# A twelve-stage decoder: exponentials per head on ScalarE, wide softmaxes normalized before the turn, heads' products on tiles of TensorE, new order lists

## The chip, the cores and the metric

One Trainium2 chip, all eight cores running the same program. Each core takes four of the 32 batch units; nothing passes between cores. The metric is the device time in microseconds of the slowest core. Differences in it are given against the kernel before.

## The reference, cut to what matters

The input x is [32, 128 tokens, 128]. Four layers follow each other, each of a self-attention, a cross-attention to a context of 77 rows, and an MLP; after every one of the twelve, `x = layernorm(x + f(x))`. The kernel's stages carry the layer and the kind: l0a, l0x, l0f, ... l3f. The parts the change touches most:

```python
# l0x, l2x: 16 heads of 8; softmax over 77 context rows (l2x adds a bias per head, row and column)
attn = softmax(einsum('bnhd,bmhd->bhnm', q * scale, k) + bias);  x = einsum('bhnm,bmhd->bnhd', attn, v)
# l1a: 16 heads of 64, window of 32 tokens, ternary weights   # l1x: 16 heads of 64, 77 context rows, gated
attn = softmax(q @ k.T * 64**-0.5 [+ window]);  out = (attn @ v).reshape(128, 1024) @ w_out.T
# l3a: 16 heads of 64, causal linear attention: relu + 1e-3, no softmax
# l3x, twice, 8 heads of 16: features' softmaxes, not tokens'
A = einsum('bhsd,bhse->bhde', softmax(K / 2), V);  Bm = einsum('bhsd,bhde->bhse', softmax(Q / 2 [+ mask]), A)
y = ln(y + Bm.reshape(b, w, h * dd) @ Wo.T)   # a raw reshape: 8 tokens of one head make one row
# l1f, l3f: activations rounded to 8 bits per token, ternary weights
xq = clip(round(x * 127 / max|x|), -128, 127) / scale;  out = xq @ ternary(w).T
```

## The kernel before

Everything is resident: x lies in SBUF as [128 tokens, 4 units, 128], each weight is loaded once, and each stage's buffers take the place of older ones. Most arithmetic is fp32; TensorE makes an fp32 matmul in two passes, which the trace lists as two records, while a transpose is one. The units are worked on in two lanes (p = 0 or 1), each with four of the eight PSUM banks. "Grouped" stages (l0a, l0f, l2a, l2f) take a lane's two units side by side, l1f, l3x and l3f have all four units in flight, the others (l0x, l1a, l1x, l2x, l3a) take unit after unit in each lane.

**Order.** A stage's work on each engine is written as a generator per lane or unit (`Stage.on`, L244), cut into steps by `yield`. `ORDER` (L129) is a table of four long lists of step names; `Core.run` (L112) takes the steps of all generators in that order and so writes one in-order instruction stream per engine. An engine that waits for a semaphore in one step holds every later step of its list. SyncE (`sync_program`, L2323) issues the first loads in sequence, then waits for each stage to be done on all four engines, clears its semaphores, and issues the loads of the stage two later, whose buffers take its place. `first_loads` (L2310) gives the sequence at the start: ident and x, l0a's weights, the columns, bias rows and constants, the context, masks and wide rows, l0x's weights, then what the ternary weights and l1a need. `first_steps` (L2347) on VectorE waits for the bias rows, casts the identity and splits the rows into bf16 parts (`split_rows`, L2362); `more_constants` (L2380) is one step.

**Small heads** (`small_head_attention`, L474; l0x and l2x). Scores of 16 heads lie in three chunks of banks (6, 6 and 4 heads of 77 columns). VectorE takes the maximum and subtracts it (L731), ScalarE exponentiates a chunk at a time (L693), TensorE turns each head's weights, and multiplies each with a v of 128 columns that is zero outside the head's 8 (L622): 16 matmuls add up in one bank. Normalization follows on VectorE.

**Wide heads** (`wide_head_attention`, L1002; l1a, l1x, and l3a without a softmax). q and k are projected in eight blocks of 128 rows, two heads a block. The operand of the scores is copied to a padded buffer of twice the columns, zero where the other head's rows are (GpSimd clears it at L1062), so that eight matmuls on 128 rows (L1123) give two heads each. In l1a a bf16 matmul adds the window (L1127). Maximum (L1316) and subtraction (L1318) on VectorE, exponential (L1232) on ScalarE, a turn per head on TensorE, a copy, then 16 matmuls with the turned weights stationary and v of 65 columns moving, the last column ones (L1150). VectorE divides the outputs by the 65th column (L1332, L1334); TensorE turns the result back in eight transposes (L1158), and eight matmuls give the output.

**Ternary weights** (`ternary_weights`, L1412). VectorE rounds l1a's 24 blocks of q, k and v and the output matrix, clips, and scales every block's rows by their mean (L1461); TensorE turns them.

**Norms** (`Norm`, L1530). VectorE gets the moments and adds EPS (L1552), GpSimd raises to the power -1/2 (L1568), VectorE centres and scales (L1557, L1563, L1574). **Quantizers** (`TokenQuant`, L1579): maximum, reciprocal, rounding by adding ROUND (L1598), then `integers` (L1602) subtracts ROUND into bf16, and TensorE turns that; the factor `f` is a product on VectorE (L1700, L2231).

**l3x** (`FactorHeads`, L1860, in `factor_transformer`, L1986). Each of the two attentions has its q and k softmax in operations of their own on VectorE (L1937 to L1966). The product with the factors is copied by ScalarE (L1932), then spread to 1,024 columns by a product with a mask (L1974; on GpSimd for units 0 and 2, on VectorE for 1 and 3, by `SPREAD_ON`), after which eight matmuls (L1911) make the output. Three residual sums (L2113) and the last (L2149) are on VectorE.

## Time and profile before

| what | value |
|---|---|
| median of 3 runs | 586.38 us (585.97 to 586.54) |
| profiled execution, span of the slowest core | 557.8 us |
| the execution's own time beside the span | the profile gives the span alone; it is set beside the median of the runs |
| PE busy | 443.1 us (79%), 2872 records |
| PEld busy | 376.8 us (68%) |
| DVE busy | 392.4 us (70%), 1148 |
| ACT busy | 202.2 us (36%), 448 |
| POOL busy | 128.3 us (23%), 141 |

PE is TensorE's matmuls, PEld its weight loads (which may lie beside matmuls), DVE VectorE, ACT ScalarE, POOL GpSimd, SP SyncE. A busy share is an average over twelve stages with different limits, so the page's totals alone tell little. A row of a group gives the line, engine and operation, output<-input by the program's names, shapes, count, the busy sum in us and the mean in ns, and the engine's idle time just before, with what ended it.

### The profile page before, as it was taken

How to read it: one execution, taken by the hardware profiler on the slowest of the kernel's cores; microseconds unless marked ns; L12 is line 12 of the kernel's file. 1: busy time of each engine (PE TensorE's matmuls, PEld its weight loads, DVE VectorE, ACT ScalarE, POOL GpSimd, SP SyncE). 2: the span in 40 equal slices, each digit the busy share in tenths (PEclk: the TensorE clock that was granted, in tenths of full speed). 3: DMA queues.
4: the chain of work that ended last, by engine and by line, in shares of the span. 5: the costliest groups of instructions: out<-in, count | busy, mean ns of one | idle time of the engine just before them, and what ended most of it. 6: DMA issues, size and time to landing. Idle time of an engine off the chain costs nothing.

```text
span 557.8 us, 8214 instructions; the slowest of 8 cores (553.8 to 557.8 us)
## 1 busy us (share of the span) xinstructions
PE 443.1 (79%) x2872; PEld 376.8 (68%) x2872; DVE 392.4 (70%) x1148; ACT 202.2 (36%) x448; POOL 128.3 (23%) x141
## 2 busy tenths in 40 slices
PE   4267976969999999996257699889999997768632
PEld 3135776857997889996146488779889987657411
DVE  3999983765629546487977669555685566897897
ACT  2215245437455445463132144642211213221421
POOL 5314012564000000011355121120000000353311
PEclk9999996989999999989556789999999998897955
DMA  7600011003000010000060060030050000000000
GB/s 174 199 1 2 0 26 62 0 2 150 1 1 1 2 72 1 0 1 2 7 212 2 0 226 1 2 152 0 1 144 3 0 1 2 1 1 0 2 0 19
DMA packets 10127, 20.54 MB, mean 37 GB/s; under 512 B 2502, under 2 KB 6278, under 8 KB 9574
## 3 DMA queue, kind: packets, MB, share of 16 engines
q1 hardware_dynamic: 10086, 20.01, 11.3%
q8 instruction: 23, 0.38, 0.3%
q14 instruction: 18, 0.15, 0.1%
HBM read 19.75 MB, written 0.26 MB: 36 GB/s over the span
## 4 chain that ended last, share of the span: by engine, by line
PE 53%; DVE 25%; issue 11%; ACT 4%; DMA 3%; POOL 2%; SPq 1%; POOLq 1%; DVEq 0%; ACTq 0%
PE bank L1150 7%; PE bank L1123 6%; PE bank L1094 4%; PE bank L1104 4%; PE bank L856 3%; PE bank L1114 3%; PE bank L1168 3%; PE bank L1139 3%; PE bank L844 3%; PE bank L845 3%; PE bank L1911 2%; PE bank L593 1%; PE bank L622 1%; PE bank L606 1%; PE bank L1158 1%
## 5 line engine op out<-in xcount | busy, mean ns | idle before, releaser
L938 DVE TENSOR_TENSOR l2f_h<-l2f_sg,bank 128x256 f32<-128x256 f32 x32 | 13.2, 419 | 20.4 <-ACT l2f_sg L889 16.4
L1911 PE MATMUL bank<-l3x_w_l3x_wo,l3x_lt 128*128 128x128 f32 x128 | 20.1, 325 | 4.2 <-DVE l3x_lt L1974 3.1
L1911 PEld LDWEIGHTS bank<-l3x_w_l3x_wo,l3x_lt 128*128 128x128 f32 x128 | 19.3, 239 | 5.0 <-DVE l3x_lt L1974 3.5
L856 PEld LDWEIGHTS bank<-l2f_w_l2f_w,l2f_h 128*128 128x128 f32 x128 | 16.9, 191 | 7.1 <-DVE l2f_h L938 5.6
L889 ACT ACTIVATE l2f_sg<-bank 128x256 f32<-128x256 f32 x32 | 12.1, 384 | 25.9 <-PE bank L845 25.9
L856 PE MATMUL bank<-l2f_w_l2f_w,l2f_h 128*128 128x128 f32 x128 | 18.1, 279 | 4.3 <-DVE l2f_h L938 4.3
L844 PE MATMUL bank<-l2f_xT,l2f_w_l2f_w 128*128 128x256 f32 x64 | 19.2, 382 | 0.0
L845 PE MATMUL bank<-l2f_xT,l2f_w_l2f_w 128*128 128x256 f32 x64 | 19.0, 379 | 0.0
L1568 POOL TENSOR_TENSOR l1x_n_rstd<-l1x_n_ve,w_const 128x1 f32<-128x1 f32 x8 | 4.7, 582 | 58.4 <-DVE l1x_n_ve L1552 58.4
L309 PE MATMUL bank<-w_ident,w_x 128*128 128x128 f32 x16 | 4.3, 392 | 16.5 <-DMA w_x<-in_x 6.2
L1568 POOL TENSOR_TENSOR l3a_n_rstd<-l3a_n_ve,w_const 128x1 f32<-128x1 f32 x4 | 2.2, 553 | 62.9 <-DVE l3a_n_ve L1552 62.9
L1123 PE MATMUL bank<-l1a_kT,l1a_qT 128*128 128x256 f32 x64 | 16.6, 381 | 0.0
L1568 POOL TENSOR_TENSOR l1a_n_rstd<-l1a_n_ve,w_const 128x1 f32<-128x1 f32 x8 | 4.4, 551 | 52.9 <-DVE l1a_n_ve L1552 52.9
L1316 DVE TENSOR_REDUCE l1a_top<-bank 128x4 f32<-128x512 f32 x16 | 10.9, 681 | 8.0 <-PE bank L1127 8.0
L622 PE MATMUL bank<-l2x_eT,l2x_v 96*128 96x128 f32 x128 | 16.0, 275 | 0.0
L622 PE MATMUL bank<-l0x_eT,l0x_v 96*128 96x128 f32 x128 | 15.9, 275 | 0.0
L622 PEld LDWEIGHTS bank<-l2x_eT,l2x_v 96*128 96x128 f32 x128 | 15.4, 192 | 0.7 <-issue 0.4
L1322 DVE TENSOR_TENSOR l3a_w<-bank,w_const 128x512 f32<-128x512 f32 x16 | 10.8, 688 | 6.7 <-PE bank L1123 6.6
L523 POOL TENSOR_TENSOR l0x_kspread<-l0x_kT,w_const 128x1232 f32<-128x1232 f32 x4 | 10.2, 2553 | 22.4 <-ACT l0x_kT L674 22.4
L622 PEld LDWEIGHTS bank<-l0x_eT,l0x_v 96*128 96x128 f32 x128 | 15.2, 193 | 0.0
L1568 POOL TENSOR_TENSOR l3x_n_rstd<-l3x_n_ve,w_const 128x1 f32<-128x1 f32 x12 | 10.0, 835 | 22.3 <-DVE l3x_n_ve L1552 22.3
L593 PE MATMUL bank<-l0x_kspread,l0x_q 128*128 128x462 f32 (+1 forms) x24 | 12.7, 617 | 3.0 <-DVE l0x_q L750 3.0
(531 smaller groups left out, 1393.2 us busy)
## 6 DMA issues: line engine op xcount, KB each, us to landing
l2x_fb<-in_fside SPq DMA_DIRECT2D x4, 616.0 KB, 8.3
l2f_w_l2f_w<-in_l2f_w SPq DMA_DIRECT2D x1, 2048.0 KB, 8.9
w_l1a_qkv<-in_l1a_qkv SPq DMA_DIRECT2D x1, 1536.0 KB, 9.6
l1x_w_l1x_wkv<-in_l1x_wkv SPq DMA_DIRECT2D x1, 1024.0 KB, 7.8
l2f_w_l2f_w<-in_l2f_w SPq DMA_DIRECT2D x1, 1024.0 KB, 12.4
l3x_w_l3x_wo<-in_l3x_wo SPq DMA_DIRECT2D x2, 512.0 KB, 4.1
l1f_w_l1f_wide<-in_l1f_wide SPq DMA_DIRECT2D x1, 960.0 KB, 5.2
w_l1a_out<-in_l1a_out SPq DMA_DIRECT2D x1, 512.0 KB, 10.8
```

Of the source, the lines that this page charges most:

```text
L593: last = pe.matmul(out, q[:, p, :], kspread[:, p, h0:h1, :], start=True, stop=not masked)
L622: last = pe.matmul(bank[p][PV][:, 0:T], v[:, p, h * D:(h + 1) * D], eT[:, p, h, :], start=(h == 0), stop=(h == HEADS - 1))
L844: pe.matmul(pg(c, p)[0:m, :], wg, res.xT[:, p, :], start=True, stop=True)
L845: pe.matmul(pu(c, p)[0:m, :], wu, res.xT[:, p, :], start=True, stop=True).then_inc(hidden_done[p], 1)
L856: last = pe.matmul(ybank(y, p)[:, b * D:(b + 1) * D], h[:, p, c % buffers, b * T:(b + 1) * T], w, start=(k == 0 and b == 0), stop=(k == le ...
L1094: last = pe.matmul(bank[p][Q[half]][:, (c % 4) * T:(c % 4 + 1) * T], wq[:, c * 128:(c + 1) * 128], xT[:, p, :], start=True, stop=True)
L1104: last = pe.matmul(bank[p][KB[half]][:, (c % 4) * K:(c % 4 + 1) * K], wk[:, c * 128:(c + 1) * 128], src, start=True, stop=True)
L1114: pe.matmul(bank[p][V[half]][0:K, :], src, wv[:, half * 512:(half + 1) * 512], start=True, stop=True).then_inc(v_done, 1)
L1123: last = pe.matmul(bank[p][c][:, at * K:(at + 2) * K], whole[:, p, f, :], padded[:, p, f, :, :].rearrange("p a k -> p (a k)"), start=(at = ...
L1150: last = pe.matmul(bank[p][OB[c]][:, (h - h0) * (HD + 1):(h - h0 + 1) * (HD + 1)], w[:, p, h, :], v[:, p, h, :], start=True, stop=True)
L1568: pool.tensor_tensor(self.rstd[:, p, :], self.ve[:, p, :], self.core.mhalf[:, 0:self.g], ALU.pow).then_inc(self.rstd_ready, 1)
L1911: last = pe.matmul(self.area(t, 0), self.lt[:, t, r * T:(r + 1) * T], self.wo[:, r, :], start=(r == 0), stop=(r == self.R - 1))
```

## The change

1. **Exponentials.** In the four softmax stages the maximum is taken with a minus sign, and ScalarE does one activation per head with that column as its bias; VectorE's subtraction goes.
2. **Wide softmaxes (l1a, l1x)** are normalized before they are turned: per chunk a sum, a reciprocal and a product on VectorE. v is now the stationary operand (64 columns) and the turned weights move, so that the output comes already turned, two heads of a pair on rows 0-63 and 64-127. The turning of the heads and the division of the outputs go.
3. **Small heads' values** go in column tiles of 32: four matmuls of each of four tiles add up, tile after tile in turn; v shrinks from 2,176 to 640 columns.
4. **Scores in l1a and l3a** are 16 matmuls on 64 rows each, 128 columns, alternately on the upper and lower rows and into two banks; the padded buffer and its clearing go there, and its copies are 8 of 512 columns instead of 16 half-height ones.
5. **Ternary weights**: q, k, v blocks are no longer scaled; the scales of q and k go into ScalarE's copy of q, those of v into ScalarE's copies of the turned output matrix, in blocks of 128 columns; -ROUND is a bias in ScalarE's copies of the turned q, k and v.
6. **Norms and quantizers**: EPS and the factors `f` are added or multiplied on GpSimd; `integers` goes, fp32 values are turned and -ROUND is a bias of the copy.
7. **l3x**: q's and k's softmax are joined (256 columns), the mask is added by TensorE, the product with the factors is two matmuls of 256 columns whose halves VectorE transposes in blocks of 32x32 (two operations of 128x256), the output is two matmuls, and the residuals are added by a matmul with the identity; the last by GpSimd's `xb`.
8. **Loads**: SyncE's queue has ident, x and the weights of l0a and l0x, then the late ones; ScalarE's queue starts with the columns, one bias row, the context, constants, the other rows, masks and wide rows. `more_constants` is several steps.
9. **New order lists** on all four engines.

```diff
@@ small_head_attention
-                for h in range(4 * c, 4 * c + 4):
-                    last = pe.matmul(bank[p][PV][:, 0:T], v[:, p, h * D:(h + 1) * D], eT[:, p, h, :],
-                                     start=(h == 0), stop=(h == HEADS - 1))
+                for i in range(4):
+                    at = (4 * i + c) * (TILE + hd) - c * hd
+                    last = pe.matmul(bank[p][PV][TILE * i:TILE * (i + 1), 0:T], v[:, p, at:at + TILE], eT[:, p, 4 * c + i, :],
+                                     start=(c == 0), stop=(c == 3))
@@
-                act.activation(e[:, p, h0:h1, :], e[:, p, h0:h1, :], ACT.Exp).then_inc(exped, 1)
+                for h in range(h0, h1):
+                    src = e[:, p, h, :] if biased else bank[p][SCORE_BANK[c]][:, (h - h0) * S2:(h - h0 + 1) * S2]
+                    last = act.activation(e[:, p, h, :], src, ACT.Exp, bias=top[:, p, h:h + 1])
@@
-                dve.tensor_tensor(e[:, p, h0:h1, :], src, top[:, p, h0:h1].unsqueeze(2).to_broadcast([P, h1 - h0, S2]),
-                                  ALU.subtract).then_inc(shifted, 1)
@@ wide_head_attention, scores of l1a and l3a
+                for f in range(4 * half, 4 * half + 4):
+                    at = f % 4
+                    for a in range(2):
+                        rows = slice(HD * a, HD * a + HD)
+                        last[a] = pe.matmul(bank[p][2 * half + a][:, at * K:(at + 1) * K], whole[rows, p, f, :],
+                                            padded[rows, p, f, :], start=(at == 0), stop=(kind != "window"),
...
@@ wide_head_attention, values
+                for h in range(8 * half, 8 * half + 8):
+                    rows, at = slice(HD * (h % 2), HD * (h % 2) + HD), h % 8 // 2
+                    last = pe.matmul(bank[p][PV[half]][rows, at * T:(at + 1) * T], v[:, p, h, :], w[:, p, place[h], :],
+                                     start=True, stop=True)
...
@@ wide_head_attention, on VectorE
+        def normalize_weights(t):
+            for c, (h0, h1) in enumerate(CHUNKS):
...
+                dve.tensor_reduce(sums[:, p, h0:h1], e[:, p, h0:h1, :], AX.X, ALU.add).then_inc(summed, 1)
...
+                dve.reciprocal(rinv[:, p, h0:h1], sums[:, p, h0:h1]).then_inc(inverted, 1)
...
+                dve.tensor_tensor(e[:, p, h0:h1, :], e[:, p, h0:h1, :],
+                                  rinv[:, p, h0:h1].unsqueeze(2).to_broadcast([P, h1 - h0, K]), ALU.mult).then_inc(e_ready, 1)
@@ Norm
-        dve.tensor_scalar(self.ve[:, p, :], self.mv[:, p, :, 1], EPS, None, ALU.add).then_inc(self.eps_added, 1)
@@
+        pool.tensor_scalar(self.ve[:, p, :], self.mv[:, p, :, 1], EPS, None, ALU.add).then_inc(self.eps_added, 1)
@@ FactorHeads
+        for u in range(2):
+            last = pe.matmul(self.wide(t, u), self.qT[:, t, 4 * u:4 * u + 4, :].rearrange("p r a -> p (r a)"),
+                             self.am[:, t, :, :].rearrange("p h d -> p (h d)"), start=True, stop=True)
@@
-        for r in range(self.R):
-            last = pe.matmul(self.area(t, 0), self.lt[:, t, r * T:(r + 1) * T], self.wo[:, r, :],
-                             start=(r == 0), stop=(r == self.R - 1))
+        pe.matmul(self.area(t, 0), self.core.ident, before, start=True, stop=False)
+        for u in range(2):
+            last = pe.matmul(self.area(t, 0), self.rows[:, t, u, 0, :], self.wo[:, u, :], start=False, stop=(u == 1))
@@
+        for u in range(2):
+            last = dve.transpose(self.rows[:, t, u, :, :].rearrange("p x (h a) -> p h x a", h=self.H), self.wide(t, u))
@@ build
+            for tile, dram, group in beside:
+                act.dma_start(tile, dram).then_inc(core.loaded[group][0], 16)
```

## Rows read from the trace of the kernel before

**Rows 1.** The page's first line: the span and its cores
```profile
span 557.8 us, 8214 instructions; the slowest of 8 cores (553.8 to 557.8 us)
```

**Rows 2.** Busy time by stage: length, PE, PEld, DVE, ACT, POOL, clock, DMA, GB/s
```profile
0.00:37.00 37.00, 12.49 (x47) 8.88 (x47) 26.96 (x79) 7.61 (x20) 15.48 (x18) 1.00 0.51 140
37.00:84.70 47.70, 39.06 (x256) 30.97 (x256) 43.83 (x110) 17.67 (x42) 10.66 (x12) 1.00 0.06 13
84.70:121.40 36.70, 28.70 (x163) 24.57 (x164) 22.94 (x100) 16.46 (x28) 17.14 (x20) 0.85 0.05 18
121.40:196.80 75.40, 74.14 (x529) 65.64 (x529) 42.43 (x101) 41.21 (x75) 14.67 (x14) 0.98 0.08 29
196.80:269.70 72.90, 64.83 (x506) 58.91 (x505) 47.00 (x131) 35.47 (x74) 7.45 (x12) 0.96 0.04 14
269.70:298.40 28.70, 14.02 (x72) 10.50 (x69) 21.71 (x76) 7.19 (x15) 13.10 (x15) 0.56 0.34 106
298.40:319.40 21.00, 14.85 (x61) 11.20 (x61) 14.74 (x36) 5.04 (x16) 6.78 (x6) 0.66 0.01 2
319.40:364.00 44.60, 40.39 (x268) 34.50 (x269) 32.74 (x85) 22.03 (x48) 9.31 (x12) 0.93 0.19 72
364.00:408.00 44.00, 42.08 (x268) 38.35 (x268) 24.64 (x91) 14.10 (x33) 5.00 (x4) 1.00 0.13 49
408.00:475.00 67.00, 63.44 (x436) 56.38 (x434) 45.10 (x108) 14.80 (x36) 2.73 (x5) 0.97 0.11 31
475.00:538.70 63.70, 41.74 (x242) 33.55 (x242) 54.96 (x184) 15.85 (x57) 23.50 (x20) 0.82 0.00 1
538.70:557.80 19.10, 7.35 (x39) 3.40 (x38) 15.31 (x53) 4.79 (x9) 2.52 (x4) 0.50 0.05 14
```

**Rows 3.** The chain that ended last, in order of time: start, length, what
```profile
143.72 3.52 PE bank L1150 x32
...
148.99 0.87 PE bank L1158 x8
...
423.31 3.51 PE bank L1123 x16
```

**Rows 4.** Groups of instructions by form: VectorE's shift and ScalarE's exponential in l1a
```profile
L1318 DVE TENSOR_TENSOR l1a_e<-bank,l1a_top 128x512 f32<-128x512 f32 x16 | 11.1, 691 | 0.6
...
L1232 ACT ACTIVATE l1a_e<-l1a_e 128x512 f32<-128x512 f32 x16 | 10.1, 631 | 12.2 <-DVE l1a_e L1318 12.2
```

**Rows 5.** Timeline of ScalarE, 19 to 20 us: two biased copies
```profile
19.14 0.54 ACT L674 ACTIVATE l0x_kT<-bank,w_cols 128x77 f32<-128x77 f32 x2
```

**Rows 6.** Timeline of VectorE: start, length, what [idle before it]
```profile
10.23 0.23 DVE L2358 CAST ident<-w_ident 128x128 f16<-128x128 f32 x1 [8.34 <-DMA w_rows<-in_rows]
...
59.84 2.04 DVE L1461 TENSOR_SCALAR w_l1a_qkv<-w_l1a_qkv,row_scale 128x128 f32<-128x128 f32 x10
```

**Rows 7.** Group by form: TensorE's turning of x at a grouped stage's start
```profile
L309 PE MATMUL bank<-w_ident,w_x 128*128 128x128 f32 x16 | 4.3, 392 | 16.5 <-DMA w_x<-in_x 6.2 <-DMA l0f_w_l0f_sd<-in_l0f_sd 5.6 <-DMA l2a_w_l2a_wo<-in_l2a_wo 4.3
```

**Rows 8.** VectorE by line in l1f: EPS added, integers taken (ns min/median/max)
```profile
L1552 DVE TENSOR_SCALAR l1f_n_ve<-l1f_n_mv x12: 153/154/155, 239.1 to 297.1; 128x1 f32<-128x1 f32 x12
...
L1602 DVE TENSOR_SCALAR l1f_q_q<-l1f_q_t x8: 226/328/428, 249.8 to 288.3; 128x128 bf16<-128x128 f32 x4, 128x512 bf16<-128x512 f32 x4
```

**Rows 9.** Timeline of VectorE in l2f
```profile
368.04 0.42 DVE L938 TENSOR_TENSOR l2f_h<-l2f_sg,bank 128x256 f32<-128x256 f32 x1 [4.06 <-POOL l3a_v L1066]
```

**Rows 10.** Groups by form, l3x: spread on VectorE, output matmuls on TensorE
```profile
L1974 DVE TENSOR_TENSOR l3x_lt<-l3x_bT,w_const 128x1024 f32<-128x1024 f32 x4 | 10.2, 2549 | 0.3 <-ACT l3x_bT L1932 0.3
...
L1911 PE MATMUL bank<-l3x_w_l3x_wo,l3x_lt 128*128 128x128 f32 x128 | 20.1, 325 | 4.2 <-DVE l3x_lt L1974 3.1 <-POOL l3x_lt L1974 1.0
```

**Rows 11.** Timelines of VectorE and GpSimd in l3x, 495 to 500 us
```profile
495.53 0.59 POOL L1568 TENSOR_TENSOR l3x_n_rstd<-l3x_n_ve,w_const 128x1 f32<-128x1 f32 x1 [0.38 <-DVE l3x_n_ve L1552]
...
497.23 2.44 POOL L1974 TENSOR_TENSOR l3x_lt<-l3x_bT,w_const 128x1024 f32<-128x1024 f32 x1 [1.11 <-ACT l3x_bT L1932]
...
497.38 2.44 DVE L1563 SCALAR_TENSOR_TENSOR l3x_y<-l3x_s,l3x_n_rstd,l3x_w_l3x_wide 128x128 f32<-128x128 f32 x1
```

More of the change, by code:

```diff
@@ L1131, in weigh @@
[L1131 to L1141 removed]
+            if cross:
+                for c, (h0, h1) in enumerate(CHUNKS):
+                    for f in range(h0 // 2, h1 // 2):
+                        at = 2 * f - h0
+                        last = pe.matmul(bank[p][c][:, at * K:(at + 2) * K], whole[:, p, f, :],
+                                         padded[:, p, f, :, :].rearrange("p a k -> p (a k)"), start=(at == 0),
+                                         stop=True, skip_group_check=True)
+                    last.then_inc(scores_done, 1)
+                return
@@ new lines, in scores @@
+            for half in range(2):
+                last = [None, None]
+                for f in range(4 * half, 4 * half + 4):
[4 more added lines that the diff above has]
+                                            padded[rows, p, f, :], start=(at == 0), stop=(kind != "window"),
+                                            skip_group_check=True)
+                for a in range(2):
+                    if kind == "window":
+                        last[a] = pe.matmul(bank[p][2 * half + a][:, :], core.identb[:, :],
+                                            core.bandb[:, :].unsqueeze(1).to_broadcast([P, 4, T]),
+                                            start=False, stop=True, skip_group_check=True)
+                    last[a].then_inc(scores_done, 1)
@@ L1211, in projected @@
                     act.wait_ge(q_done, count(t, 2, half))
+                    if kind == "window":
+                        for c in range(4 * half, 4 * half + 4):
+                            last = act.activation(whole[:, p, c, :], bank[p][Q[half]][:, (c % 4) * T:(c % 4 + 1) * T],
+                                                  ACT.Copy, scale=core.score_scale[:, c:c + 1])
+                        last.then_inc(q_ready, 1)
+                        continue
                     act.activation(whole[:, p, 4 * half:4 * half + 4, :].rearrange("p c t -> p (c t)"), bank[p][Q[half]][:, :],
@@ L1240, in weights, with values @@
                 yield
+        def values(t):
+            if t >= LANES:
+                act.wait_ge(y_done, count(t - LANES))
+            for half in range(2):
+                if half:
+                    yield
+                act.wait_ge(o_done, count(t, 2, half))
+                act.activation(oT[:, p, 4 * half:4 * half + 4, :].rearrange("p c t -> p (c t)"), bank[p][PV[half]][:, :],
+                               ACT.Copy).then_inc(oT_ready, 1)
         def turned_heads(t):
@@ L1271, in _ @@
             yield
-            turned_heads(t)
+            if soft:
+                yield from values(t)
+            else:
+                turned_heads(t)
             if exists(t + LANES):
@@ L2024, in _ @@
         core.wait_load(pool, "const")
-        for k, m in enumerate((m1, m2)):
-            if SPREAD_ON[t] == "gpsimd":
-                yield
-                m.spread_heads(pool, t)
+        core.wait_load(pool, "l3x")
+        st.x_ready(pool, t)
+        pool.tensor_tensor(xb[:, t], core.x[:, t:t + 1, :], w["b3x"].unsqueeze(1), ALU.add).then_inc(xb_ready, 1)
+        for k in range(2):
             yield
@@ L2355, in first_steps @@
     dve.memset(core.ones_sq[:, :], 1.0)
+    dve.memset(core.less_round[:, :], -ROUND)
     core.wait_load(dve, "first")
@@ L2358, in first_steps @@
     dve.tensor_copy(core.ident16[:, :], core.ident)
-    split_rows(core, dve, slice(0, 1), 1, core.first_filled)
+    for _ in split_rows(core, dve, slice(0, 1), 1, core.first_filled):
+        pass
 def split_rows(core, dve, at, n, done):
@@ L2488, in build @@
     more_constants(core)
-    loads = first_loads(core)
+    loads, beside = first_loads(core)
     with nc.Block() as block:
```

565 lines of the change are left out of this document (295 added, 270 removed).

## The prediction, made before the changed kernel was built or timed

> **What bounds the kernel now.** I read the page's first line, then a table of busy time by stage, then the chain of waits, then single timelines. The profiled execution spans 557.8 us on its slowest core, and its eight cores lie within 4 us [rows 1]; the median of the runs, 586.4 us, is 28.6 us more, which lies around the span. I take those 28.6 us as unchanged and work against the span. The table [rows 2] is to be read as twelve stages in sequence with different limits. TensorE is full in l1a (74.1 busy of 75.4 us), l1x (64.8 of 72.9), l2x (40.4 of 44.6), l2f (42.1 of 44.0) and l3a (63.4 of 67.0); VectorE leads in l0a, l0x (27.0 + 43.8 of 84.7 us) and l3x (55.0 of 63.7); l0f, l1f, l2a and l3f are chains of waits with no full engine. So what the change saves counts only where it falls on a stage's own engine. The chain [rows 3] shows the unit price on TensorE: a head's weighting is 32 passes (16 fp32 matmuls, two passes each) in 3.52 us, 0.11 us a pass; the wide scores are 16 passes of 256 columns in 3.51 us; the turning of the heads costs 0.87 us a unit.
>
> **Column and row tiles.** The weighting of values keeps its 32 passes a unit but spreads them over two tiles (l1a, l1x) or four (l0x, l2x). The trace has no tiled pass; bounds: nothing gained, up to all tiles at once (halved or quartered). I take half for all four stages, since the two passes of one fp32 matmul stay on one tile and only neighbours can overlap: 4 units x 3.52 / 2 = 7.0 us of TensorE a stage. The 64-row scores go from 16 passes of 256 columns to 32 of 128 on two row halves: bounds 0 and half; I take half, 7.0 us each in l1a and l3a. The turning goes in l1a and l1x, 4 x 0.87 = 3.5 us each. TensorE's busy time becomes 56.6 in l1a (74.1 - 17.5), 54.3 in l1x, 33.4 in l2x, 56.4 in l3a.
>
> **What fills the stage then.** A slimmer TensorE waits more for its partners, so I lower its filled share from 0.93-0.98 to 0.89: l1a 63.6 us (**-11.8**), l1x 61.0 (**-11.9**), l2x 0.88 of 38.0 (**-6.6**), l3a 63.4 (**-3.6**).
>
> **Exponentials per head.** VectorE loses the shift, 0.69 us per 512 columns [rows 4]. ScalarE now issues 16 operations a unit instead of 3 or 4: 0.27 us for 77 columns (two biased copies took 0.54 [rows 5]); with 0.63 for 512 [rows 4] the slope gives 0.31 for 128. In l1a 64 x 0.31 = 20 us replace 10.1, so ScalarE goes from 41.2 to 51; in the 77-column stages it gains about 10 us: l0x 27, l1x 45, l2x 32. Each stays below TensorE or VectorE [rows 2], so I cost it at nothing; if TensorE shrinks more than I take, it is next in l2x. Normalizing before the turn adds to VectorE a sum and a product of 0.69 and a reciprocal per chunk: l1a at most 42.4 - 11.1 + 22.2 + 3 = 57 us, less about 8 since the products over the head outputs leave. That is close under TensorE's 56.6 and is the rival below.
>
> **l0a and l0x.** The first cast on VectorE waits 8.34 us for the bias rows' load until 10.23 [rows 6]. The change puts x, ident and the first stages' weights on SP's queue, and the rest as eight issues on ScalarE's, with only one row ahead; I take 5 us. The shift was 4 units x 1232 columns = 6.7 us; the 24 row-scale products of the ternary weights go (ten took 2.04 [rows 6]): 4.9 us. VectorE is the bound here, so 16.6, of which l0x's longer exponentials return some: **-14**. The eight issues stand ahead of ScalarE's first copy, which waits for x anyway; ScalarE is busy 7.6 of those 37 us [rows 2]. Without that cover they would cost l0a up to a few us.
>
> **l0f.** At grouped starts TensorE waited 5.6 us for the expert weights' load and 4.3 for l2a's [rows 7]; with the late loads on a shorter SP queue and earlier releases: **-5** and 2 of the 4.3.
>
> **l1f, l2a.** The integer step of the quantizers (0.23 + 0.43 us a unit) and 12 EPS additions of 0.154 leave VectorE [rows 8], 4.5 us, the factors about 1 more; I take 4 on the path, with those 2: **-6**. l3f has the same steps fewer: **-1.5**. The fp32 transposes and the -ROUND at ScalarE's eviction take the place of like operations.
>
> **l2f.** One product waited 4.06 us on GpSimd's filling of l3a's padded buffers [rows 9]. That fill goes with the padding: **-4.1**; late next would be TensorE, 42.1 of 44.
>
> **l3x.** VectorE's four spreads (10.2 us) go, and of 64 output matmuls (128 passes, 20.1 us) 16 stay [rows 10]. The joined softmax halves the number of its operations, the residual moves to TensorE, EPS to GpSimd, and 16 block transposes of 128x256 come in. They are shown nowhere: bounds 0.42 us (the elementwise 128x256 of [rows 9]) and 2.55 (the 128x1024 of [rows 10]); I take 0.42, the same columns, 6.7 us in all. VectorE's 46 instructions a unit become about 31. While GpSimd spread for 2.44 us, a VectorE product of 128x128, started 0.15 us later, also took 2.44 [rows 11]; four such collisions go, some 4 us after overlap. In sum 55.0 falls to about 38, and a chain of waits lies above: **-15**.
>
> The Trainium skill (SBUF — State Buffer, "Who interferes with whom") says that the port pair shared by VectorE and GpSimd is an exclusive lock; the pair of 2.44 us rows agrees. By it the new product e x 1/sum, which reads SBUF twice, could be held by GpSimd's steps.
>
> **EPS on GpSimd.** VectorE's 0.154 us leaves, and an operation and a hop go in ahead of the power on GpSimd (the power took 0.59 [rows 11]). Bounds a norm: -0.15 (hidden) to +0.6; queued behind it are only its own next steps. Taken 0.3 on each of 12 stage ends: **+3.5**. The factors and l3x's operand for the last residual hide on GpSimd, which is busy 23.5 of 63.7 us in l3x, some 10 of them four spreads like the one of 2.44 that go [rows 2, 11]. The new orders I cost by the fill of 0.89 alone; they let l0a's last VectorE step and l2a's stand earlier in VectorE's list, the former at place 46 of 592 instead of 72 of 572.
>
> **Sum.** -14 -5 -11.8 -11.9 -6 -6.6 -4.1 -3.6 -15 -1.5 +3.5 = -76.0: span 481.8, time **510.5 us**.
>
> **Rivals.** *A, tiles don't overlap.* Passes stay at 0.11, TensorE is 70.6 in l1a and unchanged in l2x and l3a. For it: fp32 passes on one tile are already back to back. The terms lose 10.7 (l1a), 5 (l1x), 6.6, 3.6 and 5 (l0x): 76 - 31 = 45, time 541. *B, another partner takes TensorE's place.* VectorE with normalization (up to 57 us in l1a), longer exponentials and the lane's own chain hold the fill at 0.80: l1a 70.8, l1x 67.9, l2x 41.8 us, l0x 5 worse: saving 53, time 533. For it: VectorE and TensorE would stand within a few us of each other; against it: two lanes interleave, and l1a now reaches 0.98. *C, slower.* A tiled pass loses the overlap with its weight load. Today loads are hidden: l1a has 65.6 us of loads and 74.1 of passes within 75.4 [rows 2]. A pass at 0.22 instead of 0.11, over 4 x 4 x 32 + 2 x 4 x 32 = 768 tiled passes, adds 84 us to A: 625. It decides from a pitch of 0.17 us on (541 + 0.06 x 768 = 587). Against it: a tile's load is no longer than a full one, and full ones hide now.
>
> The Trainium skill (TensorE: Matmul & The Clock Gate, "The mechanism") says that a weight load overlaps running matmuls only when its row group differs. The trace's full-height loads hide in one row group, which speaks against a strict reading; by the strict one column tiles, which share their rows, would cost a half-width load and a pass each, an estimate of 0.16 us, and 512 such passes give about 567. The page TensorEngine Tiling (Array Packing), "Key Properties", adds that a change of tiling mode drains TensorE; by it a little would be added where tiled and full passes alternate.
>
> *D, the change does less than it says:* new orders put a step behind a late one and eat the rest; it would look like B at 560 or so.
>
> **Chances and range.** Forecast 0.50, A 0.20, B 0.20, C 0.05, D 0.05. Low end: four tiles at once in l0x and l2x (-7), fill 0.95 in l1a, l1x, l3a (-12), EPS hidden (-4): 488. High end: A (541), EPS at 0.6 (+4) and block transposes at one microsecond rather than 0.42 partly hidden (+4): 549; the transposes at 2.55 alone would give 510.5 + 34 = 544, inside it. Differences below 0.2% are what a measurement can't tell from none. Faster 0.92, within 0.2% 0.02, slower 0.06: C, 0.05, and the 0.01 of D that lies beyond its figure; the 0.02 is D too.
>
> **What the changed profile would show.** Right: weighting of 32 passes in about 1.8 us a unit, l1a's and l3a's scores in 1.8; no turning rows in l1a and l1x; TensorE busy near 57 in l1a; the first cast on VectorE at 5 to 6 us; ScalarE's exponentials at 0.27 and 0.31; no 2.5 us operations in l3x; transposes near 0.42. A shows as 3.5 us for the 32 passes, B as idle time of TensorE ahead of the turn, ended by VectorE's product or ScalarE, C as over 5 us for the 32.
>
> TensorE's granted clock is 0.95 or more in the attention stages; if the idler TensorE falls to the lower level of 1.2 GHz, as in l1f (0.56 [rows 2]), passes double there, which would make the prediction wrong upward.

## The result, and the profile after

The changed kernel took 467.59 us (median of 4 runs, 465.09 to 469.53), the kernel before 586.17 (584.42 to 586.54): a ratio of 0.7954 (0.7903 to 0.8005). That is faster, and outside the range of 488 to 549. The 584 to 587 us of the kernel before are taken as a slower state of the chip, in which a later run of it at 586 us had a core of 584 us at a lower granted clock; the other times given here are medians of runs outside it. On the chip where both were run again (e5) the kernels stand at 559.56 and 470.58 us, a ratio of 0.8403 (0.8347 to 0.8460), and that is the size explained below: 89 us, where 76 were forecast. The span went from 557.8 [rows 1] to 467.5, with some 2 us beside it (469.53 for the profiled execution).

Busy time by stage of the changed kernel, the columns as in [rows 2]; a stage ends where VectorE has written x for its last unit.

```profile
0.00:30.90 30.90, 13.46 (x52) 8.89 (x52) 20.43 (x64) 8.13 (x24) 12.70 (x19) 0.83 0.57 168
30.90:71.90 41.00, 33.53 (x261) 23.21 (x262) 32.98 (x88) 27.45 (x96) 11.04 (x17) 0.83 0.13 30
71.90:103.40 31.50, 27.64 (x176) 22.95 (x177) 24.05 (x96) 16.91 (x39) 4.42 (x10) 0.95 0.01 2
103.40:166.00 62.60, 59.02 (x555) 48.09 (x554) 46.84 (x101) 45.39 (x136) 24.53 (x31) 1.00 0.10 35
166.00:228.30 62.30, 54.24 (x464) 45.25 (x463) 47.58 (x126) 45.03 (x126) 17.16 (x35) 1.00 0.05 17
228.30:250.70 22.40, 12.91 (x60) 10.34 (x60) 17.82 (x46) 6.35 (x12) 12.09 (x22) 0.58 0.48 136
250.70:265.60 14.90, 11.44 (x63) 8.84 (x60) 8.95 (x29) 4.21 (x15) 6.77 (x7) 0.84 0.01 2
265.60:303.70 38.10, 32.31 (x248) 21.21 (x249) 24.51 (x59) 28.55 (x94) 10.60 (x17) 0.86 0.26 84
303.70:351.40 47.70, 47.22 (x288) 42.85 (x288) 28.31 (x107) 17.84 (x40) 2.04 (x5) 0.97 0.13 45
351.40:410.70 59.30, 57.48 (x508) 51.22 (x506) 35.57 (x85) 14.19 (x32) 6.85 (x14) 1.00 0.08 22
410.70:450.90 40.20, 30.33 (x182) 22.54 (x182) 33.96 (x123) 13.10 (x43) 14.02 (x35) 0.94 0.00 1
450.90:467.50 16.60, 9.43 (x41) 4.58 (x41) 13.06 (x42) 5.96 (x11) 4.99 (x14) 0.60 0.05 16
```

Set against [rows 2], with the forecast beside it:

| stage | before | after | change | forecast |
|---|---|---|---|---|
| l0a, l0x | 84.7 | 71.9 | -12.8 | -14 |
| l0f | 36.7 | 31.5 | -5.2 | -5 |
| l1a | 75.4 | 62.6 | -12.8 | -11.8 |
| l1x | 72.9 | 62.3 | -10.6 | -11.9 |
| l1f, l2a | 49.7 | 37.3 | -12.4 | -6 |
| l2x | 44.6 | 38.1 | -6.5 | -6.6 |
| l2f, l3a | 111.0 | 107.0 | -4.0 | -7.7 |
| l3x | 63.7 | 40.2 | -23.5 | -15 |
| l3f | 19.1 | 16.6 | -2.5 | -1.5 |

The terms for norms (+3.5) lie inside the stages. Seven of the nine rows came within 4 us. A sum that agrees is no proof of its reasons, and some of these reasons fell.

Two cautions for this table. The cores differ in l2x although they run the same instructions: five take about 34.0 us there, two 38, and the slowest core, which the table shows, is one of the two. The row of core 6 for l2x, to be set against the 38.10 above:

```profile
264.30:298.30 34.00, 27.87 (x249) 18.19 (x250) 24.39 (x59) 28.45 (x94) 10.61 (x17) 1.00 0.30 94
```

The granted clock is 1.00 there and 0.86 on the slowest core, so 4 us of this stage go with the clock. And work can cross a boundary. These are the instructions of l2f that write or read its turned x, in the stretch of l2x, in the kernel before and in the changed one (length, PE, PEld, ACT, then as above):

```profile
319.40:364.00 44.60, 4.49 (x20) 3.25 (x20) 0.38 (x1) 0.93 0.19 72
```

```profile
265.60:303.70 38.10, 1.64 (x8) 1.50 (x9) 0.38 (x1) 0.86 0.26 84
```

Some 3 us of l2f's TensorE work ran inside l2x before and no longer do, which flatters l2x and burdens l2f.

TensorE's timeline of the changed kernel: start, length, what, with the number of passes.

```profile
120.59 1.97 PE L1187 MATMUL bank<-l1a_w,l1a_v 128*64 128x128 f32 x32
...
137.16 1.09 PE L1187 MATMUL bank<-l1a_w,l1a_v 128*64 128x128 f32 x16
138.19 0.33 PE L1109 MATMUL bank<-w_ident,l1a_xn 128*128 128x128 f32 x1
...
274.60 0.43 PE L632 MATMUL bank<-l2x_eT,l2x_v 96*32 96x128 f32 x8
...
298.94 0.64 PE L632 MATMUL bank<-l2x_eT,l2x_v 96*32 96x128 f32 x16
...
355.96 2.06 PE L1160 MATMUL bank<-l3a_kT,l3a_qT 64*128 64x128 f32 x32 [0.26 <-issue]
```

The same view of the kernel before:

```profile
143.55 3.68 PE L1150 MATMUL bank<-l1a_v,l1a_w 128*128 128x65 f32 x32
147.07 1.92 PE L1139 MATMUL bank<-w_ident,l1a_e 128*128 128x128 f32 x16
...
334.27 1.06 PE L622 MATMUL bank<-l2x_eT,l2x_v 96*128 96x128 f32 x8
...
343.88 1.95 PE L622 MATMUL bank<-l2x_eT,l2x_v 96*128 96x128 f32 x16
...
423.14 3.67 PE L1123 MATMUL bank<-l3a_kT,l3a_qT 128*128 128x256 f32 x16
```

A length in this view runs to the end of the last record, and a record lasts 0.27 us or more while the next starts after 0.11; so a length is compared only with lengths of the same view. A unit's 32 passes went from 3.68 to 1.97 us on two column tiles (with 65 moving columns before and 128 now); 16 passes went from 1.95 to 0.64 on four, and 8 from 1.06 to 0.43. The scores of a unit in l3a went from 3.67 to 2.06.

Groups of the changed kernel by form: the block transposes of l3x, and ScalarE's exponentials per head.

```profile
L2051 DVE STREAM_TRANSPOSE l3x_rows<-bank 128x256 f32<-128x256 f32 x14 | 5.3, 424 | 0.1
...
L1295 ACT ACTIVATE l1a_e<-bank,l1a_top 128x128 f32<-128x128 f32 x64 | 18.1, 423 | 4.7 <-DVE l1a_top L1390 4.7
...
L705 ACT ACTIVATE l2x_e<-l2x_e,l2x_top 128x77 f32<-128x77 f32 x64 | 16.7, 349 | 1.8 <-DVE l2x_top L742 1.7
```

The transpose costs 0.42 us as taken. The exponentials overlap each other: 64 of them are 18.1 us of busy time, 0.28 each, though one lasts 0.42; those of 77 columns are 0.26.

### The profile page after: what moved, and what is told of

Same layout as the page of the kernel before. It is cut to its first block, busy times and chain, and to the rows that moved or that the text cites. A ratio compares the mean times of both kernels' runs of the same rounds, so it can differ in the third digit from the quotient of the medians.

```text
span 467.5 us, 8369 instructions; the slowest of 8 cores (460.0 to 467.5 us)
## 1 busy us (share of the span) xinstructions
PE 389.0 (83%) x2884; PEld 310.0 (66%) x2884; DVE 334.1 (71%) x955; ACT 233.1 (50%) x660; POOL 127.2 (27%) x223
## 4 chain that ended last, share of the span: by engine, by line
PE 58%; DVE 20%; ACT 11%; issue 5%; DMA 2%; POOL 1%; POOLq 1%; ACTq 1%; DVEq 1%; SPq 0%
PE bank L866 5%; PE bank L854 4%; PE bank L855 4%; PE bank L1129 4%; PE bank L1119 4%; PE bank L1216 4%; PE bank L1139 4%; PE bank L615 3%; PE bank L1160 3%; PE bank L1199 3%; PE bank L602 3%; ACT l1a_e L1295 2%; PE bank L632 2%; DMA w_rows<-in_rows 2%; PE bank L1177 2%
## 5 line engine op out<-in xcount | busy, mean ns | idle before, releaser
L899 ACT ACTIVATE l2f_sg<-bank 128x256 f32<-128x256 f32 x32 | 11.6, 382 | 25.7 <-PE bank L855 25.7
L948 DVE TENSOR_TENSOR l2f_h<-l2f_sg,bank 128x256 f32<-128x256 f32 x32 | 12.8, 418 | 15.0 <-ACT l2f_sg L899 14.8
L1295 ACT ACTIVATE l1a_e<-bank,l1a_top 128x128 f32<-128x128 f32 x64 | 18.1, 423 | 4.7 <-DVE l1a_top L1390 4.7
L705 ACT ACTIVATE l2x_e<-l2x_e,l2x_top 128x77 f32<-128x77 f32 x64 | 16.7, 349 | 1.8 <-DVE l2x_top L742 1.7
L1295 ACT ACTIVATE l1x_e<-bank,l1x_top 128x77 f32<-128x77 f32 x64 | 15.1, 365 | 3.0 <-DVE l1x_top L1390 3.0
L705 ACT ACTIVATE l0x_e<-bank,l0x_top 128x77 f32<-128x77 f32 x64 | 14.6, 357 | 2.9 <-DVE l0x_top L742 2.8
L1199 PEld LDWEIGHTS bank<-l3a_v,l3a_w 128*128 128x128 f32 x128 | 14.7, 192 | 0.5 <-issue 0.5
L1199 PE MATMUL bank<-l3a_v,l3a_w 128*128 128x65 f32 x128 | 14.8, 274 | 0.0
L532 POOL TENSOR_TENSOR l2x_kspread<-l2x_kT,w_const 128x1232 f32<-128x1232 f32 x4 | 9.0, 2258 | 19.4 <-ACT l2x_kT L684 19.4
L855 PEld LDWEIGHTS bank<-l2f_xT,l2f_w_l2f_w 128*128 128x128 f32 x64 | 12.6, 196 | 1.8
L615 PE MATMUL bank<-w_ident,l0x_e 128*77 128x128 f32 x64 | 11.1, 333 | 2.6 <-ACT l0x_e L705 2.6
L1656 POOL TENSOR_SCALAR l1x_n_ve<-l1x_n_mv 128x1 f32<-128x1 f32 x8 | 2.1, 266 | 39.8 <-DVE l1x_n_mv L1639 39.6
L1302 ACT ACTIVATE l1a_w<-bank 128x512 f32<-128x512 f32 x16 | 9.3, 638 | 7.2 <-PE bank L1177 7.2
```

The source lines that it names most:

```text
L532: pool.tensor_tensor(kspread[:, p], kT[:, p, :].unsqueeze(1).to_broadcast([P, HEADS, S2]), core.mask_h8.unsqueeze(2).to_broadcast([P, HEAD ...
L615: last = pe.transpose(bank[p][c][0:S2, j * T:(j + 1) * T], e[:, p, 4 * j + c, :], core.ident)
L705: last = act.activation(e[:, p, h, :], src, ACT.Exp, bias=top[:, p, h:h + 1])
L855: pe.matmul(pu(c, p)[0:m, :], wu, res.xT[:, p, :], start=True, stop=True).then_inc(hidden_done[p], 1)
L1199: last = pe.matmul(bank[p][OB[c]][:, (h - h0) * (HD + 1):(h - h0 + 1) * (HD + 1)], w[:, p, place[h], :], v[:, p, h, :], start=True, stop=True)
L1295: last = act.activation(e[:, p, h, :], scores_in(p, c)[:, h - h0, :], ACT.Exp, bias=top[:, p, h:h + 1])
```

## The experiments

The changed kernel (467.6 to 470.6 us) is the base of e1 to e4, e9, e10 and e13 to e16, the kernel before that of e6 to e8 (559.6), e11 and e12 (561.3 on their chip). e9 to e16 ran on other chips than the changed kernel did, beside the kernel before (561 to 563 there); those built on the changed kernel are compared by their ratio to it, which for the changed kernel is 0.8403. Where one number is given for a stage, it sets the slowest core of a run against the slowest core of its base. Each ran in at least three rounds.

**e5, both kernels once more.** No edit.

> The changed kernel once more, on the same chip as the kernel before and the next runs. If what was put down as 28.6 us around the span of the kernel before belonged to disturbed runs, both kernels show 2 us around their spans here, and the ratio is near 467.5 / 559.6 = 0.835; if the change really took 26 us outside the span, the ratio is near 0.80.

Measured: ratio 0.8403; the ten runs of the kernel before lie at 557.9 to 561.8, with spans of the slowest core of 556 to 560, always some 2 us less. The 28.6 us that the prediction put around the span were no part of the kernel.

**e1, column tiles one after the other.**

```diff
-                for h in range(8 * half, 8 * half + 8):
+                for h in [8 * half + 2 * k + a for a in range(2) for k in range(4)]:
...
-                    at = (4 * i + c) * (TILE + hd) - c * hd
-                    last = pe.matmul(bank[p][PV][TILE * i:TILE * (i + 1), 0:T], v[:, p, at:at + TILE], eT[:, p, 4 * c + i, :],
-                                     start=(c == 0), stop=(c == 3))
+                    at = (4 * c + i) * (TILE + hd) - i * hd
+                    last = pe.matmul(bank[p][PV][TILE * c:TILE * (c + 1), 0:T], v[:, p, at:at + TILE], eT[:, p, 4 * c + i, :],
+                                     start=(i == 0), stop=(i == 3))
```

> The changed kernel, with the matmuls of the values in another order: in all four softmax stages those of one column tile follow each other, where they took the tiles in turn. Nothing is added or left out. Theory: tiles overlap only when the neighbour is on another tile, so each of the 32 passes of a unit goes from 0.055-0.06 us back to 0.11, 16 units x 1.6 us = 26 us more of TensorE, of which most lies on the path: 18 to 26 us slower than the changed kernel. Rival (a pass is shorter because its tile is narrower, whatever its neighbour): pitch unchanged, within 2 us of the changed kernel.

Measured: 484.3 us, 14 to 17 slower. TensorE's timeline of e1:

```profile
138.00 1.58 PE L1187 MATMUL bank<-l1a_w,l1a_v 128*64 128x128 f32 x16
...
283.06 1.06 PE L632 MATMUL bank<-l2x_eT,l2x_v 96*32 96x128 f32 x8
```

Against 1.09 and 0.43 above: the overlap is real, and comes from having another tile near. The narrower tile gives nothing by itself: eight passes on one tile of 32 columns take 1.06 us here, as long as the eight on the full array in the kernel before. The 16 in l1a are eight on one tile and then eight on the other; they take 1.58 and not the 1.92 of 0.27 + 15 x 0.11, so some three passes of the second tile run beside the last ones of the first. The edit also turns the heads in another order, at the same number of operations. The stages answer very differently: l2x grew by 7.1, which is what its TensorE got (16 passes in 1.53 us instead of 0.64, eight times), l0x by 6 to 8, l1x by 1.8, l1a by 0.6, though l1a's TensorE also got some 4 us more.

**e2, row halves one after the other.** The loop over the two halves goes outside that over the four blocks.

> The changed kernel, with the 64-row score matmuls of l1a and l3a in another order: four on the upper rows, then four on the lower, where they alternated. Theory: overlap needs the other row half next: 32 passes go from 2.25 us a unit to 3.5, 8 units x 1.25 = 10 us, 7 to 10 slower than the changed kernel. Rival (a 64-row pass is cheaper by itself): no difference.

Measured: 479.8 us; a unit of scores in l3a takes 2.82 instead of 2.06 us (3.5 expected; here too some passes of the other half run beside the last of one); l1a 66.8 (+4.2), l3a 62.4 (+3.0), on all cores. The rest of the growth lies in stages that the edit does not touch, and is spread between cores (spans of 465.5 to 479.4). Overlap of rows is real too.

**e7, column tiles alone, on the kernel before** (l0x and l2x; v of 640 columns, tiles in turn).

> The kernel before with one part of the change: in l0x and l2x the products with v in four column tiles taken in turn. TensorE loses some 10 us in each. Theory (l2x is TensorE's, l0x is VectorE's): l2x shorter by 5 to 8, l0x by 0 to 3, the time by 5 to 11. Rival (the chain of max, shift, exponential and turn sets the pace of both): under 3 us in all.

Measured: 562.3 us, ratio 1.004 (1.0002 to 1.0077): nothing gained. Busy time in l2x of e7:

```profile
320.60:365.50 44.90, 35.73 (x267) 25.47 (x268) 32.88 (x86) 22.64 (x49) 9.30 (x12) 0.86 0.19 71
```

TensorE's busy time fell from 40.39 [rows 2] to 35.73 and the stage stayed at 44.9. So even with 4.7 us less of it, the stage was no shorter: the 0.91 busy TensorE alone did not hold l2x. But 16 passes in 0.64 instead of 1.95 us, eight times, are 10 us less, and half of that came back: the granted clock of the stage fell from 0.93 to 0.86 (on seven of eight cores; 0.83 on the other), and the stage now changes 22 times between full and tiled passes. What the tiles would give at an unchanged clock no run shows.

**e11, exponentials per head alone, on the kernel before.** The edit reached l0x and l2x only, not l1a and l1x as its expectation says.

```diff
-                act.activation(e[:, p, h0:h1, :], e[:, p, h0:h1, :], ACT.Exp).then_inc(exped, 1)
+                for h in range(h0, h1):
+                    src = e[:, p, h, :] if biased else bank[p][SCORE_BANK[c]][:, (h - h0) * S2:(h - h0 + 1) * S2]
+                    last = act.activation(e[:, p, h, :], src, ACT.Exp, bias=top[:, p, h:h + 1])
+                last.then_inc(exped, 1)
```

> The kernel before with one part of the change: the maximum taken negated, one exponential per head on ScalarE with it as bias, no shift on VectorE, in l0x, l2x, l1a and l1x. Theory (the chain through VectorE sets the pace of l0x and l2x, TensorE that of l1a): l0x shorter by 4 to 7, l2x by 3 to 7, l1a and l1x by 0 to 3 each, in all 8 to 16. Rival (ScalarE's 16 operations in a row lengthen the chain as much as the shift did): within 3 of the kernel before.

Measured: 573.0 us, **slower** by 2.1% (1.6 to 2.7), neither theory nor rival: l0x 52.7 (+5.4), l2x 53.2 (+8.6). That is the slowest core, and part of it is the clock. The row of l2x on a core where the clock stayed as before, and on the slowest:

```profile
316.40:366.40 50.00, 40.49 (x267) 34.34 (x268) 28.03 (x76) 29.92 (x89) 9.30 (x12) 0.93 0.17 64
```

```profile
321.40:374.50 53.10, 43.46 (x267) 37.45 (x268) 28.10 (x76) 30.41 (x89) 9.29 (x12) 0.87 0.17 60
```

At 0.93 l2x is 5.4 us longer than before; in l0x the cores with 0.96 are only 0.7 longer. The chain of e11 in l2x, and TensorE's waits there, the second fence from e11 and the third from the kernel before (waiting instruction <- what ended it: us in total, times, longest):

```profile
341.13 4.02 ACT l2x_e L695 x16
```

```profile
PE bank L606 <- ACT l2x_e L695: 9.9, 4, 3.4
```

```profile
PE bank L606 <- ACT l2x_e L693: 4.8, 2, 3.8
```

Sixteen exponentials in a row hold ScalarE for 4.0 us, and under the old lists TensorE stands behind them: 9.9 us instead of 4.8 (9.8 on the cores at 0.93 too). In the changed kernel the same wait is 1.9 us; that the lists do this, and not the tiles beside them, is argued, as no run has the new lists with the old operations.

**e12, both on the kernel before.**

> The kernel before with both: exponentials per head (all four softmax stages) and column tiles in l0x and l2x. The tiles alone gave nothing. Theory (either limit alone holds l2x, so the two together give more than the sum): l2x shorter by 3 to 5 more than with the exponentials alone. Rival (the lane's chain holds it in any case): the same as with the exponentials alone within 1 us.

Measured: 566.9 us, ratio 1.0104, 6 us less than e11; l0x 47.7 and l2x 51.2, so the tiles now give up to 5.0 and 2.0 us, which alone gave none. In l2x that is less than the theory's 3 to 5 and more than the rival's 1; the edit, too, reached l0x and l2x only. Under the old lists the pair is still a loss.

**e3, the shift back on VectorE in all four softmax stages of the changed kernel.**

> The changed kernel with VectorE's subtraction of the maximum put back and one exponential a chunk on ScalarE, in l0x, l2x, l1a and l1x; the rest as changed. VectorE gets 6.7 + 6.7 + 11 + 7 = 31 us more, ScalarE about 30 less. Theory (VectorE is a limit in l0x and close to one in l1a and l1x with the normalization): 12 to 20 us slower than the changed kernel, l0x by 5 or more. Rival (TensorE bounds all but l0x): 4 to 8 slower.

Measured: 498.1 us, 28 to 30 slower, more than either expected. Busy time in l1a of e3, on the slowest core and on the one with the highest clock there:

```profile
105.00:179.20 74.20, 63.71 (x553) 51.82 (x551) 57.12 (x118) 38.14 (x87) 24.32 (x31) 0.93 0.10 29
```

```profile
104.30:175.50 71.20, 60.74 (x555) 48.90 (x554) 57.27 (x117) 38.48 (x88) 24.34 (x31) 0.98 0.09 31
```

l1a grew by 11.6 us on the first and by 8.6 on the second, where VectorE got 10.4, though VectorE is 0.77 to 0.80 busy there; the other 3 us go with the clock, 0.93 instead of 0.98. l1x grew by 8.7 (6.4 on the least), l2x by 4.0 (7.6 on cores that had 34.0), l0x by some 2. With the normalization on VectorE before the turn, that engine's work lies on the way from scores to TensorE.

**e4 and e6, the order lists sorted by stage,** of the changed kernel and of the kernel before. Nothing else is edited.

> The changed kernel with its order lists sorted by stage: each engine does all steps of a stage before any of the next, within a stage in the new lists' order; VectorE's constants and the ternary steps stay where they stood. Theory: the new lists' mixing of neighbouring stages is what gave l1f with l2a 12.5 us where 6 were forecast, and part of l3x: 15 to 30 us slower than the changed kernel. Rival (the gain there is fewer operations): under 5 us slower.

> The kernel before with its own order lists sorted by stage, as was done with the changed kernel (which grew by 102 us, to 569). Theory (the operations alone are what the change saves, and both sets of lists hide about the same): the kernel before grows by 80 to 110 us, to 640 to 670. Rival (the new lists hide far more than the old ones): it grows by 60 or less, to at most 620, and the operations alone are worth 50 or less.

Measured: e4 569.2 us (+99 to +102), far more than either expectation; e6 640.3 (+81, 1.1443 of the kernel before), as its theory had it. Busy time in l1f and l2a, of e6 first, then of e4:

```profile
291.00:330.60 39.60, 9.19 (x45) 4.80 (x46) 33.68 (x112) 7.57 (x14) 10.10 (x16) 0.50 0.24 77
330.60:362.20 31.60, 18.41 (x81) 14.21 (x79) 11.53 (x34) 5.30 (x12) 3.48 (x4) 0.55 0.00 1
```

```profile
258.70:300.10 41.40, 12.03 (x44) 6.27 (x45) 29.48 (x84) 8.41 (x14) 15.92 (x36) 0.50 0.27 74
300.10:331.70 31.60, 19.92 (x82) 15.95 (x81) 9.82 (x33) 5.30 (x12) 2.58 (x6) 0.50 0.00 1
```

With stages apart the two kernels differ by 71 us, so mixing is worth some 20 more in the new lists than in the old. Where: l1f with l2a is 71.2 and 73.0 us apart, equal, against 49.7 and 37.3 mixed. l3x is 73.3 and 52.2 apart, 63.7 and 40.2 mixed: a difference of 21.1 and 23.5, so most of that gain comes with the operations and their order inside the stage, which the sorting keeps. TensorE, alone with l1f, runs at a granted 0.50, its lower level of 1.2 GHz; over the whole kernel sorting lowers the granted clock from 0.93 to 0.82 in the changed kernel and from 0.87 to 0.83 in the one before, so the cost of sorting holds lost overlap and lost clock together.

**e15, sorted at three boundaries only** (up to l1x, l1f, l2a, from l2x).

> The changed kernel with its lists sorted at three boundaries only: everything up to l1x, then l1f, then l2a, then everything from l2x on. Theory (the mixing of l1f and l2a with their neighbours hides these two, which have no full engine): 40 to 65 us slower than the changed kernel, nearly all of it in l1x to l2x, over half of the 102 that sorting everything cost. Rival (the cost of sorting lies evenly at all boundaries): 20 to 30.

Measured: 514.0 us, 43 to 46 slower: l1f 41.5 (+19), l2a 31.6 (+15 to 17), l2x 50.5 (+12), l1x shorter by 1 to 5, the others as before. The mixing around l1f and l2a is a little under half of the 102, where over half was expected.

**e13, the quantizers' old work beside the new.** After each rounding VectorE makes a bf16 subtraction and a small product that nobody reads.

> The changed kernel with the removed VectorE work of the quantizers put back beside it, unused: after each rounding in l1f and l3f a bf16 subtraction of the whole row and one small product, some 4 x (0.23 + 0.43 + 2 x 0.17) = 4 us a stage. Theory (fewer operations shortened l1f by 4, as the prediction had it): l1f with l2a 3 to 5 us longer and l3f 1 to 3. Rival (the new order lists shortened l1f and l2a, and VectorE has room): l1f with l2a within 1.5 us.

Measured: 476.6 us, ratio 0.8522. Core 6 against core 6 of e5, two cores at a like clock: l1x, l1f and l2a together 102.9 against 99.8 (+3.1, nearly all within l1x, where l1f's first steps run), l3f 17.5 against 14.7 to its last write (+2.8); other cores show up to 6 in the three stages. So the operations do count, near what was taken (4) in l1f and above it (1.5) in l3f; they are not the whole 12.4. As nothing waits for the added work, this prices the time on the engine, not the step that left the chain.

**e8, a narrow spread on the kernel before.** It leaves out six of eight column groups of the spread and of the output matmuls in l3x.

> The kernel before, leaving out three quarters of the spread in l3x (256 columns instead of 1,024, on the same engines) and six of the eight output matmuls of each attention. VectorE and GpSimd lose some 7 us each, TensorE 15. Theory (the spreads, their collisions and the output are the larger part of the 23.5 us that l3x lost): l3x shorter by 14 to 20. Rival (fewer operations on VectorE's chain are): by 10 or less.

Measured: 549.4 us, ratio 0.9813; l3x 54.1 (-9.6), as the rival had it (10 or less). Busy time in l3x of e8:

```profile
476.80:530.80 54.00, 35.05 (x145) 24.38 (x146) 44.36 (x184) 16.17 (x58) 12.52 (x20) 0.66 0.00 1
```

TensorE has 97 records fewer than in [rows 2] and its busy time falls only from 41.7 to 35.1, for its granted clock falls from 0.82 to 0.66. In the changed kernel, 14 us shorter, it is 0.94.

**e14 and e16, parts of l3x undone in the changed kernel:** the joined softmaxes split in halves; the residual sums back on VectorE.

> The changed kernel with l3x's joined softmax operations split again into q's and k's halves on VectorE: five operations more per attention, 8 attentions, about 5 x 0.15 to 0.2 us each, some 7 us of VectorE. Theory (VectorE's instruction chain is l3x's limit, and its shortening is the 14 us of l3x that the narrow spread did not give): l3x 5 to 8 us longer. Rival (waits between engines are the limit): under 3.

> The changed kernel with the three residual sums of each unit of l3x back on VectorE (12 of about 0.285 us, 3.4 us, each with a wait for the one after) and their matmuls with the identity gone. Theory (VectorE's chain limits l3x): l3x 3 to 5 us longer. Rival (the joined softmaxes gave under 2 of their 7 us, so the waits between engines limit l3x, and the sum rides in one of them): under 1.5.

Measured: e14 470.1 us, l3x 41.3 (+1.1): VectorE's busy time rose by 1.5 us only, where 7 were expected, as the halves are that much cheaper. e16 472.8 us, l3x 42.1 (+1.9), between its theory and its rival. Each stage time holds on nearly every core (the changed kernel has 40.2 on all eight); the whole times, ratios of 0.8384 and 0.8412, can't be told from the changed kernel's.

**e9, EPS back on VectorE.**

> The changed kernel with the EPS addition of every norm back on VectorE (0.15 us each), GpSimd left with the power alone. Theory of the prediction (the hop through GpSimd is on the path at 12 stage ends at 0.3 us): 3 to 4 us faster than the changed kernel. Rival (the addition is hidden, and VectorE misses the time in l1f and l3x): 1 to 5 slower.

Measured: 475.4 us, ratio 0.8462 (0.8414 to 0.8511) against 0.8399 and 0.8403 of e10 and e5: about 3 us slower, with intervals that overlap. On all eight cores l1x is 1.7 us longer, l3x 1.1 and l3f 0.7, which makes the 3.

**e10, all first loads on one queue.**

> The changed kernel with all first loads on SyncE's queue in the old sequence (x, ident, l0a's weights, then columns, rows and the rest, then l0x's). Theory (the second queue gave 5 us): l0a and l0x together 4 to 6 us longer. Rival (the new order of steps hides the late rows): under 2.

Measured: 469.8 us, as the changed kernel; l0a 32.8 (+1.9), l0x 39.8 (between the 38.9 and 41.0 of the two profiles of the changed kernel). VectorE's first cast in the changed kernel, then in e10:

```profile
5.83 0.23 DVE L2441 CAST ident<-w_ident 128x128 f16<-128x128 f32 x1 [3.94 <-DMA w_x<-in_x]
```

```profile
6.20 0.23 DVE L2441 CAST ident<-w_ident 128x128 f16<-128x128 f32 x1 [4.31 <-DMA w_rows<-in_rows]
```

The cast stood at 10.23 before [rows 6]. Of the 4.4 us it gained, one queue keeps 4.0: they come from what is loaded ahead of it, one bias row in place of all, and not from the second queue.

## Why the prediction was right and wrong

**The base.** The step that failed first is the one that took the difference of 28.6 us between span and median as lying around the span and unchanged. Both kernels have 2 us around their spans (e5); the median and the span that were subtracted belong to executions of different length. With 2 us in place of 28.6 the forecast is 483.8 us and its low end 461, so this step by itself put the result outside the range. By the span, 481.8 was forecast and 467.5 came, and those 14 us lie in the steps that follow.

**Column tiles, row tiles.** The half for two tiles was right: 3.68 became 1.97, 1.71 us a unit where 1.76 were taken. Four tiles run all at once, the bound that the prediction named and did not take: passes of one tile stay 0.11 apart, and four tiles share each step, so 16 passes take 0.30 + 3 x 0.11 = 0.63 (0.64 measured) and l2x's TensorE is spared some 10 us, not 7. Row halves gave 1.61 us a unit (3.67 to 2.06) of the 1.75 taken. Rival A fell (e1, e2), rival C too. But the step from TensorE's saving to the stage's was wrong in l2x and l1a: the tiles alone gave l2x nothing (e7), and their overlap is worth 0.6 us in l1a (e1). l2x's -6.5 met the forecast by another way: tiles, exponentials and order together, of which the first alone gave nothing and the second alone did harm, and with 3 us of l2f's work moved out of the stage; on the five cores at the full clock l2x lost 10.6.

The Trainium skill (TensorE: Matmul & The Clock Gate, "The mechanism") lets a weight load overlap only where the row group differs; here tiles that share all their rows do overlap (16 passes with their loads in 0.64 us), so the measurement decides against its strict reading and the estimate of 567 us. The drain at a change of mode (the Trainium skill, TensorEngine Tiling (Array Packing), "Key Properties") does show. In the kernel before, the last of the 32 passes starts at 143.55 + 3.68 - 0.27 = 146.96 and the next full pass at 147.07, 0.11 later; in the changed kernel the last of 16 tiled passes starts at 137.16 + 1.09 - 0.27 = 137.98 and the next, full one at 138.19, 0.21 later. So it is throughout: a core makes 99 such changes (18 before), none of them in under 0.20 us, while from one full group to the next 0.11 is common. At 0.09 us more for each, the 24 in l2x and 25 in l1a cost TensorE some 2 us a stage; the prediction named this and gave it no term, and its 56.6 us for l1a came out as 59.0.

**Exponentials per head at nothing.** Wrong in both directions: under the old lists they cost 12 us in two stages (e11), some of it through the clock; in the changed kernel, where VectorE got the normalization, undoing them costs 28 (e3). Their length was taken well (0.28 for 128 columns against 0.31).

**The fill of 0.89** came out as 0.94 in l1a, 0.87 in l1x, 0.85 in l2x, 0.97 in l3a. Rival B did not decide the time, but its mechanism stood close: 10 us more on VectorE are 8.6 to 11.6 in l1a. The clock that the prediction feared did not fall: over the whole kernel the granted clock rose from 0.87 to 0.93. Only in l2x and l0x do some cores lie lower, which makes l2x 4 us longer there.

**The order lists**, costed "by the fill of 0.89 alone", are the term most missed: their mixing is worth some 100 us in the changed kernel and 81 before (e4, e6). The surplus shows in l1f and l2a, -12.4 for -6. Of the 12.4, 3 or more are operations (e13); the rest is put down to the lists, as the two stages apart take as long in either kernel (71.2 and 73.0). How much of the lists' worth is overlap and how much the higher clock that comes with it, no run separates.

**l3x,** -23.5 for -15, was mis-sized. The spreads and the output matmuls carry 9.6 (e8), the residuals 1.9, the joined softmaxes 1.1, EPS about 1. These are parts taken one at a time in two kernels, and need not add up. The remaining 10 us are not settled by a run: that the higher clock of a denser TensorE carries a part is argued from the 0.66 and 0.94, not shown.

**l2f and l3a,** -4.0 for -7.7. In l2f the 4.06 us wait went, yet the stage grew by 3.7 us and its TensorE busy time by 5.1, mostly as matmuls of its own that had run in l2x now lie in it; a wait that went from VectorE seems worth nothing in a stage where TensorE is busy 47.2 of 47.7 us. l3a fell by 7.7 (3.6 taken), its TensorE by 6. **EPS** had the wrong sign: +3.5 taken, about -3 measured. **Loads**: the first cast came as forecast (5.83), but by the order of the loads; the second queue is worth 1.9 us in l0a and nothing in the whole time (e10).

## What to carry to other kernels

Compare a median only with a profiled execution whose own time is known: a gap between span and median may lie between two executions, not around the span. Look at more cores than the slowest: two cores with the same instructions and another clock show what the clock is worth. An engine that is 0.9 busy need not hold its stage; whether a saving counts is told by one kernel with that part alone. An operation's price and its surroundings belong together: here the same exponentials cost 12 us in one kernel, and undoing them in the other costs 28, so judge a part with an order made for it, and price the order first by sorting it away.

## What the runs showed of the hardware

Fp32 passes of 128 moving columns follow each other at 0.11 us on one tile, be it 32 columns or all 128 wide (8 passes in 1.06 us in e1 and in the kernel before); tiles in turn run beside each other, two in the time of one (32 passes in 1.97 for 3.68) and four in the time of one (16 in 0.64 for 1.95). A change between full and tiled passes costs about 0.09 us (0.20 where 0.11 is usual). A small activation after another of its kind starts before the first has ended: 0.28 us of busy time where one lasts 0.42. And in two runs, where work was taken from TensorE its granted clock fell, 0.82 to 0.66 in l3x of e8 and 0.93 to 0.86 in l2x of e7, which returned part of the saving; in the changed kernel, whose stages are shorter, it rose instead. The same 38.1 us of l2x at 0.86 are 34.0 at 1.00.
